# A causal attention core: how the row maxima of four hyperbolic heads reach the scores, and how the products with the values are placed

### What is the reference?

```python
q = _apply_rot(q, cos, sin); k = _apply_rot(k, cos, sin)
outs.append(_sdpa(q[:, :N1], k[:, :N1], v[:, :N1], 1.0 / math.sqrt(HD)))              # 6 heads
outs.append(_hyp_attn(q[:, N1:N1 + N2], k[:, N1:N1 + N2], v[:, N1:N1 + N2], curvature))  # 4 heads
outs.append(_sdpa(qn, kn, v[:, N1 + N2:], math.sqrt(HD)))                             # 6 heads

def _hyp_attn(q, k, v, curv):
    tq = jnp.sqrt(1.0 / curv + jnp.sum(q * q, axis=-1, keepdims=True))
    tk = jnp.sqrt(1.0 / curv + jnp.sum(k * k, axis=-1, keepdims=True))
    inner = jnp.einsum('bhtd,bhsd->bhts', q, k) - tq * jnp.swapaxes(tk, -1, -2)
    dis = jnp.sqrt(1.0 / curv) * jnp.arccosh(jnp.maximum(-curv * inner, 1.0 + 1e-07))
    scores = 1.0 / (1e-06 + dis) + _causal_bias(...)
    return jnp.einsum('bhts,bhsd->bhtd', jax.nn.softmax(scores, axis=-1), v)
```

### Which lines change?

The four columns of negated maxima are written four times, at columns 0, 32, 64 and 96 of a 128-wide operand whose other columns stay zero, so that the transpose yields four copies, on partitions 0 to 3, 32 to 35, 64 to 67 and 96 to 99. The three parts are then made in place on the partitions where they stay: ScalarE casts all 128 partitions into `stack`, VectorE subtracts on 64 to 127, ScalarE casts the remainder there, and VectorE subtracts on 96 to 127. The matmul that adds the shift takes all 128 partitions of `stack`, with a 0/1 stationary operand `pick` for each head that has ones at its rows of partitions 0, 64 and 96. The three DMAs per item are gone. The transpose of the maxima moves from after the second group's products to before MAIN 3, and its wait on the output of item `now` becomes one on that of item `post`. The casts on ScalarE and the subtractions on VectorE move earlier; `top_scores` and `clamp` move behind `raw 3`. Each lot of 12 products with the values is issued in three lots of 4, one key tile each, between MAIN units.

```diff
-        qs = sb("qs", [PARTS, 2, NHYP, T], BF16)
-        ones = sb("ones", [PARTS, 128], BF16)
+        stack = sb("stack", [128, 2, T], BF16)
+        pick = sb("pick", [128, NHYP, 128], BF16)
...
-        neg_h = sb("neg_h", [128, 2, 2, NHYP])
+        neg_h = sb("neg_h", [128, 2, 2, 128])
...
-        spread_h = sb("spread_h", [128, 2, NHYP])
+        spread_h = sb("spread_h", [128, 2, 128])
...
+            for j, at in enumerate((0, 64, 96)):
+                nc.gpsimd.affine_select(out=pick[:], in_=pick[:], compare_op=ALU.not_equal, fill=1.0, base=-at,
+                                        pattern=[[-1, NHYP], [0, 128]], channel_multiplier=1).then_inc(masked, 1)
+                pool.wait_ge(masked, 17 + j)
...
-                nc.gpsimd.tensor_tensor(spread_h[:, u], neg_h_rest[:, u].to_broadcast([128, NHYP]),
-                                        block_mask[:], ALU.mult).then_inc(S["spread"].sem, 1)
-
-            def lay(n, u, p):
-                pool.wait_ge(S["lo"].sem, S["lo"].at(n, p + 1))
+                nc.gpsimd.tensor_tensor(spread_h[:, u].rearrange("p (r w) -> p r w", r=4)[:, :, 0:NHYP],
+                                        neg_h_rest[:, u].unsqueeze(2).to_broadcast([128, 4, NHYP]),
+                                        block_mask[:].unsqueeze(1).to_broadcast([128, 4, NHYP]), ALU.mult)\
+                    .then_inc(S["spread"].sem, 1)
+
+            def lay(n, u):
+                pool.wait_ge(S["lo"].sem, S["lo"].at(n, 1))
                 pool.sem_inc(passed, 1)
                 for part in range(PARTS):
-                    to = qs[part:part + 1, u, :, :] if p else q[DEEP + part:DEEP + part + 1, u, 0:NS, 0:T]
-                    pool.dma_start(to, shift[0:NHYP if p else NS, u, p, part, :]).then_inc(laid[u][p], 16)
+                    pool.dma_start(q[DEEP + part:DEEP + part + 1, u, 0:NS, 0:T], shift[:, u, part, :])\
+                        .then_inc(laid[u], 16)
...
                 if s == 3:
-                    over(bank, 0, T, ones[:], qs[:, u, a, 0:T])
-                    last = over(bank, T, T - 128, ones[:], qs[:, u, a, 128:T])
+                    over(bank, 0, T, pick[:, a], stack[:, u, 0:T])
+                    last = over(bank, T, T - 128, pick[:, a], stack[:, u, 128:T])
...
-            def turn(n, u, p):
+            def turn(n, u, p, posts):
                 pe.wait_ge(S["spread"].sem, S["spread"].at(n, 3 if p else 2))
-                pe.wait_ge(S["out"].sem, S["out"].at(n, 0) if p else S["out"].at((n[0], n[1] - 1), 2))
-                count = NHYP if p else NS
+                if p:
+                    pe.wait_ge(S["rest"].sem, S["rest"].at(n, 1))
+                if posts or not p:
+                    pe.wait_ge(S["out"].sem, S["out"].at((n[0], n[1] - 1), 3 if p else 2))
+                count = 128 if p else NS
...
+                products(0, 0)
                 emit((MAIN, 1), (PRE, 2), (PRE, 3))
-                products(0)
+                products(0, 1)
                 emit((MAIN, 2), (PRE, 4), (PRE, 5))
+                products(0, 2)
+                if mains:
+                    turn(now, u, 1, posts)
                 emit((MAIN, 3), (PRE, 6), (PRE, 7), (PRE, 8))
...
                 emit((MAIN, 4), (PRE, 9))
                 if posts:
+                    if mains:
+                        pe.wait_ge(S["rest"].sem, S["rest"].at(now, 2))
                     turn_back(post, pu, 3)
+                products(1, 0)
                 emit((MAIN, 5), (PRE, 10))
-                products(1)
-                if mains:
-                    turn(now, u, 1)
+                products(1, 1)
                 emit((MAIN, 6), (PRE, 11))
+                products(1, 2)
...
                 if mains:
-                    pe.wait_ge(laid[u][1], LAID * (mi + 1))
+                    pe.wait_ge(S["lo"].sem, S["lo"].at(now, 2))
                 emit((MAIN, 12))
                 if mains:
                     turn_back(now, u, 1)
+                products(3, 0)
                 emit((MAIN, 13))
-                products(3)
+                products(3, 1)
                 if pres:
-                    turn(then, tu, 0)
+                    turn(then, tu, 0, posts)
                 emit((MAIN, 14))
+                products(3, 2)
                 emit((MAIN, 15))
...
+            def first_part_hyp(n, u):
+                act.wait_ge(S["turn"].sem, S["turn"].at(n, 2))
+                nc.scalar.copy(stack[:, u], ps[:, TURNED, 0:T]).then_inc(S["hi"].sem, 1)
+
+            def second_part_hyp(n, u):
+                act.wait_ge(S["rest"].sem, S["rest"].at(n, 2))
+                nc.scalar.copy(stack[64:128, u], rest_h[64:128]).then_inc(S["mid"].sem, 1)
...
                 if mains:
+                    first_part_hyp(now, u)
                     exponential(now, u, b, 3)
-
+                    second_part_hyp(now, u)
                     exponential(now, u, b, 4)
                     exponential(now, u, b, 5)
-                    first_part(now, u, mi, 1)
...
+            def remainder_hyp(n, u):
+                dve.wait_ge(S["hi"].sem, S["hi"].at(n, 2))
+                nc.vector.tensor_tensor(rest_h[64:128], ps[64:128, TURNED, 0:T], stack[64:128, u], ALU.subtract)\
+                    .then_inc(S["rest"].sem, 1)
+
+            def third_part_hyp(n, u):
+                dve.wait_ge(S["mid"].sem, S["mid"].at(n, 2))
+                nc.vector.tensor_tensor(stack[96:128, u], rest_h[96:128], stack[96:128, u], ALU.subtract)\
+                    .then_inc(S["lo"].sem, 1)
...
                 if pres:
-                    for a in range(1, NHYP):
-                        tops(then, b, a)
-                        raw(then, tu, b, a)
-                    top_scores(then, tu, b)
+                    tops(then, b, 1)
+                    raw(then, tu, b, 1)
+                    tops(then, b, 2)
                 if mains:
                     negate_tops(now, u)
-
                 if pres:
+                    raw(then, tu, b, 2)
+                    tops(then, b, 3)
+                    raw(then, tu, b, 3)
+                if mains:
+                    remainder_hyp(now, u)
+                if pres:
+                    top_scores(then, tu, b)
                     clamp(then, tu)
-                    largest(then, tu, b, 0)
-                    square(then, tu)
+                if mains:
+                    third_part_hyp(now, u)
```

More of the change, by code:

```diff
@@ L1349, in attention_causal @@
         hu = sb("hu", [128, ALL])
-        shift = sb("shift", [NS, 2, 2, PARTS, T], BF16)
-        rest = sb("rest", [NS, 2, 2, T])
+        shift = sb("shift", [NS, 2, PARTS, T], BF16)
+        rest = sb("rest", [NS, 2, T])
+        rest_h = sb("rest_h", [128, T])
         probT = sb("probT", [128, 2, 4 * W + REST])
@@ L1359, in attention_causal @@
                                                           ("x_loaded", "y_loaded", "z_loaded", "v_loaded", "stored"))
-        laid = [[sem(f"laid{u}{p}") for p in range(2)] for u in range(2)]
+        laid = [sem(f"laid{u}") for u in range(2)]
         S = signals(ctx, nc, "g", look=LOOKS, looked=LOOKS, s=16, exp=17, shifted=NHYP, topm=1, topw=2, wc=1, hu=1,
-                    hl=1, root=1, z=1, l1=1, l2=5, score=1, hneg=2, negm=1, spread=3, turn=2, hi=2, rest=2, mid=2, lo=2,
+                    hl=1, root=1, z=1, l1=1, l2=5, score=1, hneg=3, negm=1, spread=3, turn=2, hi=2, rest=2, mid=2, lo=2,
                     pv=GROUPS, oT=GROUPS, back=GROUPS, rec=GROUPS, out=GROUPS)
-        CLEARED, READY = 17, 6
+        CLEARED, READY = 19, 6
         block = ctx.enter_context(nc.Block())
@@ L1532, in body @@
                     spread_hyp(now, u)
-                    lay(now, u, 1)
                 if here[PRE]:
                     spread_plain(then, tu)
-                    lay(then, tu, 0)
+                    lay(then, tu)
             program(pool, body)
@@ L1543, in _ @@
                 S[x].give(pe)
-            pe.wait_ge(masked, 16)
+            pe.wait_ge(masked, 19)
             def halves(bank, first, second):
@@ L1605, in main @@
                     if s == 3:
-                        bands = [(ones[:, 0:32], qs[:, u, j]) for j in range(4)]
+                        bands = [(pick[:, j, 0:32], stack[:, u]) for j in range(4)]
                     else:
@@ L1692, in emit, with products @@
                             (main if unit[0] == MAIN else pre)(unit[1], u if unit[0] == MAIN else tu, bank_of(b, unit))
[L1694 to L1699, removed]
+                def products(s, t):
+                    if s and mains:
+                        combine(now, u, mi, s - 1, t)
+                    if not s and posts:
+                        combine(post, pu, pi, 3, t)
                 if mains:
@@ L1716, in body @@
                     pe.wait_ge(x_loaded[u], 96 * (mi + 1))
-                    pe.wait_ge(laid[u][0], LAID * (mi + 1))
+                    pe.wait_ge(laid[u], LAID * (mi + 1))
                 if pres:
@@ L1733, in body @@
```

(57 more changed lines are left out.)

### What does the profiler show before the change?

The page is one execution under the profiler, slowest core; times in us unless marked ns, Lnnn a source line. Parts: engine busy times, 40 slices in busy tenths (PEclk is TensorE's granted clock), DMA queues, the critical chain, the costliest instruction groups (busy, mean ns, idle before and its releaser), DMA issues. The chain is left out here.

```text
span 5190.8 us, 89697 instructions
## 1 busy us (share of the span) xinstructions
PE 3979.1 (77%) x25263; PEld 2487.8 (48%) x25263; DVE 3421.8 (66%) x7428; ACT 2100.0 (40%) x3970; POOL 647.6 (12%) x1107
## 2 busy tenths in 40 slices
PE   6999799500088888667666776688799999799998
PEld 5777688400055555344443444466534444355544
DVE  4555444588867777656555555477677777477777
ACT  1222244575433333355555555333256666211110
POOL 0111000000000000011111111122211111122221
PEclk9999999755589999777678666799889999899999
DMA  2222244588944444443334333388744544211110
GB/s 82 74 74 75 74 180 175 187 253 326 376 115 129 130 125 128 90 81 73 71 73 79 71 71 71 95 194 191 176 114 122 126 118 121 71 55 55 50 56 28
DMA packets 511104, 617.02 MB, mean 119 GB/s; under 512 B 64889, under 2 KB 431580, under 8 KB 511004
## 3 DMA queue, kind: packets, MB, share of 16 engines
q1 hardware_dynamic: 498684, 614.41, 42.8%
q0 software_dynamic: 12320, 1.40, 0.2%
HBM read 345.06 MB, written 269.21 MB: 118 GB/s over the span
## 5 line engine op out<-in xcount | busy, mean ns | idle before, releaser
L1231 PE MATMUL ps<-k_downT,f_o 128*91 128x256 f32 x1152 | 259.7, 385 | 457.9 <-DVE f_o L1139 457.8
L3134 PE MATMUL ps<-m_we,m_xT 128*128 128x512 f32 x1104 | 507.6, 604 | 0.0
L2465 DVE TENSOR_REDUCE e_neg<-ps 128x2 f32<-128x546 f32 x512 | 369.7, 723 | 121.4 <-PE ps L2240 112.4
L1231 PEld LDWEIGHTS ps<-k_downT,f_o 128*91 128x91 f32 x1152 | 182.8, 161 | 526.6 <-issue 460.0
L2402 ACT ACTIVATE e_probT<-ps 128x546 f32<-128x546 f32 x512 | 320.6, 627 | 231.5 <-PE ps L2246 227.2
L1551 PE MATMUL ps<-g_mask_main,c_identb 128*128 128x256 bf16 x512 | 176.3, 344 | 228.6 <-DMA g_qs<-g_shift 224.3
L3069 DVE SCALAR_TENSOR_TENSOR m_acc<-ps,m_weight,m_acc 128x256 f32<-128x256 f32 x552 | 257.6, 480 | 118.8 <-PE ps L3134 105.0
L3134 PEld LDWEIGHTS ps<-m_we,m_xT 128*128 128x128 f32 x1104 | 203.7, 193 | 213.6 <-issue 196.5
L587 DVE TENSOR_REDUCE b_new<-b_gu 128x1 f32<-128x1638 f32 x64 | 119.0, 1859 | 211.1 <-ACT b_gu L654 211.1
L2240 PE MATMUL ps<-e_k,e_q 96*128 96x273 bf16 x1024 | 213.1, 292 | 28.9 <-POOL e_block_mask L2198 16.7
L654 ACT COPY b_gu<-ps 128x273 f32<-128x273 f32 x384 | 148.5, 387 | 188.6 <-PE ps L692 188.6
(11 more groups left out here) (369 smaller groups left out, 9254.1 us busy)
## 6 DMA issues: line engine op xcount, KB each, us to landing
s_gate<-b_gu SPq DMA_DIRECT2D x32, 819.0 KB, 4.1
s_up<-b_gu SPq DMA_DIRECT2D x32, 819.0 KB, 3.7
c_g<-s_gate SPq DMA_DIRECT2D x32, 819.0 KB, 7.3
s_gated<-c_g SPq DMA_DIRECT2D x32, 819.0 KB, 8.7
d_g<-s_gated SPq DMA_DIRECT2D x32, 819.0 KB, 10.2
d_u<-s_up SPq DMA_DIRECT2D x32, 819.0 KB, 10.4
s_o<-d_o SPq DMA_DIRECT2D x32, 819.0 KB
f_o<-s_o SPq DMA_DIRECT2D x32, 819.0 KB, 4.8
```

Source lines behind the costliest of these rows:

```text
L1231: last = nc.tensor.matmul(ps[0:R, t // 2, (t % 2) * D:(t % 2 + 1) * D], o[:, u, k, t * R:(t + 1) * R], downT[:, k, :], start=(k == 0), sto ...
L2465: nc.vector.tensor_reduce(neg[:, u, g // 2, :, 4 * (g % 2) + a], ps[:, bank:bank + 2, 0:T], AX.X, ALU.max, negate=True).then_inc(S["looked ...
L3134: last = nc.tensor.matmul(ps[0:R, EBANK[m % 4], :], xT[:, u, k, t * R:(t + 1) * R], we[:, k, 2 * p:2 * p + 2, :].rearrange("p e d -> p (e ...
```

### How fast was the old version?

| | |
|---|---|
| time, median of 3 | 5189.42 us |
| the profiled execution's own time | 5192.48 us |
| its span | 5190.8 us |
| PE busy | 3979.1 us (77%) |
| DVE busy | 3421.8 us (66%) |
| ACT busy | 2100.0 us (40%) |
| POOL busy | 647.6 us (12%) |
| mean granted clock of TensorE | 0.854 |
| first and last use of `qs` by a matmul | 2226.8 to 3295.2 us |
| landing of the three DMAs into `qs` after issue, median | 5.1 us |

### What happened to the run time?

Run time went down by 2.3%.

The kernel after takes 5069.82 us (median of 4 runs, 5062.04 to 5080.53), against 5190.66 us before (median of 4 runs, 5186.82 to 5193.51). The ratio is 0.9769, 95% interval 0.9749 to 0.9789: faster by 2.3%, or 121 us. The direction was forecast rightly. The time lies just outside the forecast range of 4935 to 5065 us, for the gain was put at 190 us.

The account below looks back on a forecast made before the run. The prediction took VectorE's chain, about 20 us plus some 8 us of waits, as what remains. Its terms made -6.0 us a body, -192 us over 32 items, with about 5 us longer setup: 5000 us, range 4935 to 5065.

Parts of the forecast that it names:

- The wait for the transfers: TensorE's wait before MAIN 12 for the three transfers into qs: all 7.0 us a body would go.
- The clock's share: What the removed gap gives TensorE's clock, 0.72 in the causal stage, was counted as small.
- VectorE's chain: In the causal stage, about 20 us of VectorE work with some 8 us of waits a body, said to remain.
- The early transpose: Ahead of MAIN 3: 3.0 us output wait removed, about 2.0 us lost behind score exponential, negation and GpSimd's spread.
- Clamp and square later: The two 1.6 us ScalarE passes between square and add_root become less hidden: about 1.5 us more a body.
- Two small terms: Operations grown from 4 columns to 16 and 128 add 0.5 us a body; longer setup adds about 5 us.
- The sum: Per body -7.0 - 3.0 + 2.0 + 1.5 + 0.5, so -6.0 us and a body near 28 us.

### Why was the prediction right in direction and wrong in size?

The forecast was 5000 us, in a range of 4935 to 5065 us; measured were 5069.82 us. The main cause of the measured outcome is the removal of the three transfers in front of MAIN 12 (the MAIN units are those with keys on the partitions, the PRE units those with queries there). With the three parts of the shift made in place and all else at its old place and in one lot, the kernel took 4918.84 us against 5186.61 us, 268 us less; TensorE's wait for the transfers, 217.6 us over 31 bodies, is gone. The other two parts of the change gave 151 us of this back: 92 to 115 us by the products in three lots, 36 to 59 us by the new order of transpose, clamp and square (the larger figure of each without the other). What is left is 117 us against that timing of the kernel before, and 121 us against the one beside the whole change.

- **The wait for the transfers, 7.0 us a body, counted as gone.** Right, and with it the direction: in the whole change no such wait is left. Alone it was worth more: a body went from 34.5 to 25.9 us, 8.5 us, though a wait of 0.7 us for the last part made in place remained (22.0 us in the stage).
- **The clock's share counted as small.** Wrong, the first of two steps that failed. The prediction said that VectorE's chain, about 20 us of work with some 8 us of waits, remained and would hide what the clock gives. It did not bound the body: with the parts in place alone, a body took 25.9 us, of which about 6 us were waits of VectorE. With the hole closed and nothing else moved, the granted clock of the stage rose from 0.72 to 0.87 and TensorE's busy time for the same matmuls fell from 759 to 627 us. That the body won 1.5 us beyond the wait of 7.0 us fits this, though no run held the clock fixed. The trace before had the sign of it: behind its waits of 3.0 and 6.4 us, TensorE ran at the lower of its levels, 1.2 GHz, for 6 to 10 us (the 256-column mask matmul took 0.39 to 0.42 us there and 0.28 us elsewhere), at once behind the longer wait and 1.7 us after the shorter:

```profile
3012.36 0.38 PE L1637 MATMUL ps<-c_ident,g_neg_h 128*4 128x128 f32 x2 [2.98 <-DVE g_out L1996]
...
3012.81 0.28 PE L1551 MATMUL ps<-g_mask_main,c_identb 128*128 128x256 bf16 x1
...
3014.60 0.42 PE L1551 MATMUL ps<-g_mask_look,c_identb 128*128 128x256 bf16 x1
...
3020.64 0.28 PE L1551 MATMUL ps<-g_mask_look,c_identb 128*128 128x256 bf16 x1
```

- **The products in three lots: no term in the sum at all.** This is the step that made the gain too large, and the main miss. Splitting them added 115 us in the old order and 92 us in the new one, 3.6 and 2.9 us a body. Of the 115 us, 73 come from the lot at the start of a body, whose first part was put ahead of a MAIN and two PRE units that were ready, while its own operand was not: with this lot alone split, 25.0 us of new wait for the exponential in 800 us of the stage, and VectorE's wait for its maxima from 4.1 to 47.3 us. The other three lots add 42 us. In all of them the weight load of the next full-width unit stands still behind a part that ends in wide matmuls: 110 us over the stage with all lots split in the old order, 0.9 us with them whole. Only a part of the 110 us is time lost: a whole lot holds TensorE 0.90 us, its three parts 0.60, 0.38 and 0.19 us (1.63 against 1.07, 0.64 and 0.24 us at the lower clock; medians, the whole lot with the parts in place alone, its three parts after the whole change). That is about 0.3 us a lot, and for four lots in 31 bodies an estimate of 37 us of the 115. How the rest divides among waits and the lower clock (0.78 for 0.88) was not separated.
- **The early transpose, 3.0 us won and 2.0 us lost.** The wait of 3.0 us for the output is gone (it came 29 times in 31 bodies, so it was 2.8 us a body), and the transpose waits at its new place, as was said. The size was off in the change's favour: it waits 28.8 us over 31 bodies, 0.9 us a body. The spread on GpSimd, taken at 0.84 us, took 0.22 us there.
- **Clamp and square later, ScalarE's passes less hidden, 1.5 us.** That they cost something was right, where they cost it was not. The term was put at add_root; in fact ScalarE stood waiting for the square with the copy of a sum behind it, and TensorE waited for that copy: 126.8 us in the stage for two of the four copies of a body, where it had been 4.8 us before and 40.1 us with the parts in place alone. Moving the log behind the copy brought this wait to 39.7 us and the whole change from 5069.82 to 5032.38 us. The whole new order, gain of the early transpose included, costs 36 to 59 us, 1.1 to 1.8 us a body; the prediction's terms for it made -3.0 + 2.0 + 1.5, or 0.5 us.
- **Two small terms.** Half a microsecond a body was set down for operations that grew with the columns. They hardly grew: ScalarE's cast took 0.38 us on 4 partitions and 0.39 us on 128, VectorE's subtraction 0.43 us on 4 and 0.45 us on 64. The longer setup, put at 5 us, did not show: the first matmul with the shift came at 2226.8 us before and at 2227.0 us after.
- **The sum.** Forecast -6.0 us a body, measured -3.9. The transfers and the grown operations together were put at -6.5 us and measured -8.5; the new order was put at 0.5 us and cost 1.1 to 1.8; the lots had no term and cost 2.9 to 3.6. The measured terms make -3.8 us (-8.5 + 3.6 + 1.1). The gain missing on the lots and the order was larger than the one found on the clock, and the two errors partly cancelled.

That ScalarE stands with ready work behind a late operand agrees with the Trainium skill, "TensorE: Matmul & The Clock Gate", section "Architectural detail: the array is 16× 32×32, not 1× 128×128", by which ScalarE's and VectorE's queues are strictly first in, first out; this trace shows it in the 2.11 us wait for the square, with the copy behind it, and in what moving the log gave.

The breaks between lots and units agree with the Trainium skill, "TensorEngine Tiling (Array Packing)", section "Key Properties": "Changing tiling mode (not just tile) drains the TensorE". The products run in four bands of 32 columns and the units at full width, and in these traces the weights of the next unit wait 0.44, 0.23 or 0.03 us at the full clock behind products of 273, 145 or 17 columns. So the wait is no fixed price; it goes with the length of the last matmuls.

### What carries over to other kernels?

When a change bundles a removed wait with a new order of work, give every moved piece a term of its own and ask of each what it waits for at its new place: here two of three parts cost more than half of what the first had gained. In this stage the lots of small banded matmuls were cheapest whole, with their narrowest last, and behind work that was ready; which of the three counts most was not tested. Where the stage runs at a low granted clock right behind a wait, removing the wait may be worth more than its length (here 8.5 us for 7.0), if no other engine holds the pace.

### What did the runs show of the hardware?

- The weights of a full-width unit waited behind banded f32 matmuls in proportion to the columns of these: 0.44 us behind 273 columns, 0.23 us behind 145 and 0.03 us behind 17 at the full clock, and 0.87, 0.44 and 0.04 us at the lower level of its clock. That is about 1.6 ns a column at the full clock. So a whole lot, which ends in the narrow ones, had no such break. A whole lot at the full clock, in the kernel with the parts in place alone:

```profile
2807.45 0.92 PE L1657 MATMUL ps<-g_probT,g_vp 128*32 128x273 f32 x16
...
2808.18 0.23 PE L1657 MATMUL ps<-g_probT,g_vrest 128*32 128x17 f32 x8
...
2808.34 0.10 PEld L1557 LDWEIGHTS ps<-g_mask_main,c_identb 128*128 128x128 bf16 x1
```

From its start to the next unit's weights are 0.89 us. The parts of 145 and 17 columns at the full clock, in the whole change with the log moved:

```profile
3011.62 0.45 PE L1660 MATMUL ps<-g_probT,g_vp 128*32 128x145 f32 x8
3012.00 0.10 PEld L1557 LDWEIGHTS ps<-g_mask_main,c_identb 128*128 128x128 bf16 x1 [0.23 <-issue]
...
3012.68 0.26 PE L1660 MATMUL ps<-g_probT,g_vrest 128*32 128x17 f32 x8
...
3012.86 0.10 PEld L1557 LDWEIGHTS ps<-g_mask_main,c_identb 128*128 128x128 bf16 x1
```

- GpSimd's small multiply into `g_spread_h` has a median of 0.847 us on 128x4 before and 0.845 us on 128x16 with the parts in place alone, where VectorE's clamp of 128x1698 runs beside it; after the change, with 128x16 but without the clamp beside it, the median is 0.217 us. In all kernels with the old order it is 0.843 to 0.847 us and in all with the new order 0.216 or 0.217 us, so its time goes with what runs beside it and not with its size. What the two share was not tested by a run of its own.
